# A GAT, GCN and LSTM block on one core: node tiles by parity, a reordered last round, and weight pieces spread over turns

### What is the reference?

```python
h = relu(layernorm(x))                      # x: (32, 256, 128) float32
x = x + gat(h, adj, W, a)                   # masked softmax attention over 256 nodes
h = relu(layernorm(x))
h = relu(adj @ (h @ Wg0 + bg0))             # GCN, twice
h = relu(adj @ (h @ Wg1 + bg1))
for p in range(1, 5):                       # windows of p consecutive nodes
    wins = h[:, :nw * p].reshape(B * nw, p, H)
    last = lstm_last(Wih[p-1], Whh[p-1], bih[p-1], bhh[p-1], wins)
    h[:, p-1::p] = last                     # the last node of each window is replaced
x = x + h
```

### Which lines change?

- The 128 nodes of a tile are no longer one half of a batch's 256 nodes but the even or the odd ones: partition p holds nodes 2p and 2p+1. The loads of `x` and of the adjacency matrices follow that (two nodes in one run of memory), the masks and the adjacency parts are written in the order even, odd, and a store writes every second node.
- A group of four tiles is named by (set of eight batches, parity, half of the set). With windows of four, the even nodes of a set are complete one step ahead of the odd ones. `SLOTS` places ten groups inside the last round, two of them in a step where a second PSUM bank is read out already; six follow behind the last gates, two of them summed on TensorE (`SUMMED`).
- In the last round the hidden-state joins of the step before the last come earlier, and the gates are computed in another order (I, G, O, F or F, O, I, G).
- Behind the gates, the first summed group and its copy on ScalarE stand ahead of the last tanh, the first transposed group and its add ahead of the last output of the LSTM.
- GpSimd splits one weight piece a turn from turn 7 on, and the three that remain behind the last turn. Before, turns 7, 10 and 13 had two pieces.

```diff
-    x_v = x.rearrange("b (u p) f -> p (b u) f", p=P)
-    out_v = out.rearrange("b (u p) f -> p (b u) f", p=P)
+    x_v = x.rearrange("b (p u) f -> p b (u f)", u=2)
+    out_v = out.rearrange("b (p u) f -> p b u f", u=2)
...
-        SUMMED = [8, 9, 15]
-        HALVED = [12, 13, 15, 14]
...
+        SLOTS = [[(0, 0, 0)], [(0, 0, 1)], [(0, 1, 0), (0, 1, 1)], [(1, 0, 0), (1, 0, 1)], [(1, 1, 0)], [(1, 1, 1)],
+                 [(2, 0, 0), (2, 0, 1)], []]
+        SUMMED = [(2, 1, 0), (2, 1, 1)]
+        HALVED = [(3, 1, 0), (3, 1, 1)]
+        TAIL = [(3, 0, 0), (3, 0, 1), (3, 1, 0), (3, 1, 1)]
+        ADDED = [g for slot in SLOTS for g in slot] + TAIL
+        TAIL_BANK = {(3, 0, 0): 0, (2, 1, 0): 1, (2, 1, 1): 2, (3, 0, 1): 3, (3, 1, 0): 4, (3, 1, 1): 5}
...
# GpSimd
-                for n_, piece in enumerate(pieces):
-                    if 7 + 3 * n_ // 4 == q:
-                        split_weights(*piece)
+                if q >= 7:
+                    split_weights(*pieces[q - 7])
+            for piece in pieces[PAIRS - 7:]:
+                split_weights(*piece)
             nc.gpsimd.nop().then_inc(wl_ok, 1)
...
# ScalarE
-            act.dma_start(adj_raw[:, :, :], adj.rearrange("(u p) n -> p u n", p=P)).then_inc(adj_in, 16)
+            act.dma_start(adj_raw[:, :, :], adj.rearrange("(p u) n -> p u n", u=2)).then_inc(adj_in, 16)
...
-            cell_tanh(len(ROUNDS) - 1, LAST - 1, 1)
-
-            for n_, q in enumerate(SUMMED):
+            for n_, g in enumerate(SUMMED):
+                if n_ == 1:
+                    cell_tanh(len(ROUNDS) - 1, LAST - 1, 1)
                 act.wait_ge(e_sum, n_ + 1)
...
# VectorE
-            nc.vector.tensor_scalar(adj_neg[:, :, :], adj_raw[:, :, :], 0.0, MASKED, ALU.is_equal, ALU.mult
+            nc.vector.tensor_scalar(even_odd(adj_neg), of_pairs(adj_raw), 0.0, MASKED, ALU.is_equal, ALU.mult
...
-                    ins = ins_of(to[:, :, :, 4 * q + k:N:12],
+                    first = P * (k % 2) + 2 * q + k // 2
+                    ins = ins_of(to[:, :, :, first:first + 6 * (RUNS[q] - 1) + 1:6],
...
+                        if (r, k, par) == (END, LAST - 1, 1):
+
+                            dve.wait_ge(c_lo[1], part_base[END] + LAST - 1)
+                            join(END, LAST - 2, 1)
                         cell(r, k, par)
-                        if p == LAST and k > 0:
+                        if p == LAST and k > 0 and (r, k) != (END, LAST - 1):
                             join(r, k - 1, par)
...
+                        if (r, k, par) == (END, LAST - 2, 0):
+                            dve.wait_ge(c_lo[0], part_base[END] + LAST - 1)
+                            join(END, LAST - 2, 0)
+
+            add(TAIL[0])
             result_h(END, 1)
-            for q in range(WITHIN, PAIRS):
-                if q not in SUMMED:
-                    add_pair(q)
+            for g in TAIL[1:]:
+                add(g)
...
# TensorE
+                        in_turn = gates
+                        if r == END and k > 0:
+                            in_turn = [I, G, O, F] if k == 1 else [F, O, I, G]
...
-            pe.wait_ge(c_act[0], a_total - 1)
-            residual(8)
             pe.wait_ge(c_h[0], h_total)
-            sum_pair(8)
-            residual(9)
-            sum_pair(9)
-            transpose_pair(10)
-            pe.wait_ge(d_out, WITHIN)
-            transpose_pair(11)
-            pe.wait_ge(c_act[1], a_total - 1)
-            residual(15)
+            residual(SUMMED[0])
+            sum_group(SUMMED[0])
+            pe.wait_ge(joined, 2)
+            transpose_group(TAIL[0])
+            residual(SUMMED[1])
+            sum_group(SUMMED[1])
+            transpose_group(TAIL[1])
             pe.wait_ge(c_h[1], h_total)
-            transpose_pair(12)
-            sum_pair(15)
-            transpose_pair(13)
-            transpose_pair(14)
+            transpose_group(TAIL[2])
+            transpose_group(TAIL[3])
```

More of the change, by code:

```diff
@@ L246, in preln_gat_gcn_lstm_kernel @@
         e_out = sem("e_out")
+        joined = sem("joined")
         stored = sem("stored")
@@ L289, in preln_gat_gcn_lstm_kernel, with added, bank_out, tiles_of @@
         END = len(ROUNDS) - 1
-        WITHIN = PAIRS // 2
-        SUMMED = [8, 9, 15]
-        HALVED = [12, 13, 15, 14]
[L299 to L310, removed]
+        SLOTS = [[(0, 0, 0)], [(0, 0, 1)], [(0, 1, 0), (0, 1, 1)], [(1, 0, 0), (1, 0, 1)], [(1, 1, 0)], [(1, 1, 1)],
[5 more added lines that the diff above has]
+        TAIL_BANK = {(3, 0, 0): 0, (2, 1, 0): 1, (2, 1, 1): 2, (3, 0, 1): 3, (3, 1, 0): 4, (3, 1, 1): 5}
+        def added(g):
+            if g in SUMMED:
+                return e_out, SUMMED.index(g) + 1
+            return d_out, ADDED.index(g) + 1
+        def bank_out(g):
+            for q, slot in enumerate(SLOTS):
+                if g in slot:
+                    k, par = divmod(q, 2)
+                    return 4 * par + F if k == 0 else 4 * (1 - par) + (I, G)[slot.index(g)]
+            return TAIL_BANK[g]
+        def tiles_of(g):
+            r8, u, h = g
+            b = 8 * r8 + 4 * h
+            return xs[:, :, :].rearrange("p (b u) f -> p b u f", u=2)[:, b:b + 4, u, :]
         def steps_of(r):
@@ L366, in preln_gat_gcn_lstm_kernel, with out_of, of_pairs, even_odd @@
         result_of = [result[:, i, :] for result in (result0, result1) for i in range(2)]
+        def out_of(g):
+            r8, u, h = g
+            b = 8 * r8 + 4 * h
+            return out_v[:, b:b + 4, u, :]
+        def of_pairs(a):
+            return a[:, :, :].rearrange("p u (r s) -> p u s r", s=2)
+        def even_odd(a):
+            return a[:, :, :].rearrange("p u (s r) -> p u s r", s=2)
         def wl(part, p, m):
@@ L376, in _ @@
             for (lo, cnt), arrived in zip(X_GROUPS, x_in):
-                sp.dma_start(xs[:, lo:lo + cnt, :], x_v[:, lo:lo + cnt, :]).then_inc(arrived, 16)
+                sp.dma_start(xs[:, lo:lo + cnt, :].rearrange("p (b u) f -> p b (u f)", u=2),
+                             x_v[:, lo // 2:(lo + cnt) // 2, :]).then_inc(arrived, 16)
             sp.dma_start(wraw[:, 0], w_ih_t).then_inc(lstm_w_in, 16)
@@ L387, in _, with store @@
             sp.dma_start(b1_row[:, :], b_gcn1.rearrange("(o f) -> o f", o=1).to_broadcast([P, D])).then_inc(gcn_w_in, 16)
[L390 to L398, removed]
+            def store(g, lo, hi):
+                sp.wait_ge(*added(g))
+                sp.dma_start(out_of(g)[:, lo:hi, :], tiles_of(g)[:, lo:hi, :]).then_inc(stored, 16)
+            for g in [g for slot in SLOTS for g in slot] + [(2, 1, 0), (3, 0, 0), (2, 1, 1), (3, 0, 1)]:
+                store(g, 0, 4)
+            for g in HALVED:
+                store(g, 0, 2)
             sp.wait_ge(stored, 16 * (PAIRS + len(HALVED)))
@@ L450, in _ @@
                     pool.wait_ge(adjT_in, 16)
-                    done(nc.gpsimd.tensor_copy(adjT_hi[:, :, :], adjT_raw[:, :, :]))
-                    nc.gpsimd.tensor_tensor(adjT_lo[:, :, :], adjT_raw[:, :, :], adjT_hi[:, :, :].bitcast(fp32),
+                    done(nc.gpsimd.tensor_copy(even_odd(adjT_hi), of_pairs(adjT_raw)))
+                    nc.gpsimd.tensor_tensor(even_odd(adjT_lo), of_pairs(adjT_raw), even_odd(adjT_hi).bitcast(fp32),
                                             ALU.subtract).then_inc(adjT_ok, 1)
@@ L479, in _ @@
             for part, placed in ((adjT_hi, adjP_hi), (adjT_lo, adjP_lo)):
-                by_t = part[:, :, 0:252].rearrange("p u (a q j) -> p u j q a", q=3, j=4)
                 for u in range(2):
-                    to = placed[:, u].rearrange("p (j m) -> p j m", j=4)
+                    from_t = part[:, u, :].rearrange("p (l r) -> p l r", l=2)
+                    by_t = from_t[:, :, 0:126].rearrange("p l (a q h) -> p h l q a", q=3, h=2)
+                    to = placed[:, u].rearrange("p (h l m) -> p h l m", h=2, l=2)
                     for q in range(3):
-                        nc.gpsimd.tensor_copy(to[:, :, RUN[q]:RUN[q] + 21], by_t[:, u, :, q, :].bitcast(fp32))
-                ins = nc.gpsimd.tensor_copy(placed.rearrange("p u (j m) -> p u j m", j=4)[:, :, :, 21],
-                                            part[:, :, 252:256].bitcast(fp32))
+                        nc.gpsimd.tensor_copy(to[:, :, :, RUN[q]:RUN[q] + 21], by_t[:, :, :, q, :].bitcast(fp32))
+                    ins = nc.gpsimd.tensor_copy(to[:, :, :, 21], from_t[:, :, 126:128].rearrange("p l h -> p h l").bitcast(fp32))
             done(ins)
@@ L536, in _ @@
             act.dma_start(wext[:, 1:D + 1], w_gat).then_inc(wext_in, 16)
-            act.dma_start(adj_raw[:, :, :], adj.rearrange("(u p) n -> p u n", p=P)).then_inc(adj_in, 16)
-            act.dma_start(adjT_raw[:, :, :], adj_t.rearrange("(u p) n -> p u n", p=P)).then_inc(adjT_in, 16)
+            act.dma_start(adj_raw[:, :, :], adj.rearrange("(p u) n -> p u n", u=2)).then_inc(adj_in, 16)
```

(100 more changed lines are left out.)

### Where does the old version spend its time?

How to read it: one execution, slowest core, us unless ns; L and a number is a source line. 1 busy time by engine, 2 the same in 40 slices (tenths; PEclk the granted TensorE clock), 3 DMA queues, 4 the chain that set the end, 5 groups by cost and what they waited for, 6 DMA issues and landing times.

```text
span 437.1 us, 7775 instructions
## 1 busy us (share of the span) xinstructions
PE 416.6 (95%) x2477; PEld 367.5 (84%) x2477; DVE 380.9 (87%) x995; ACT 300.5 (69%) x573; POOL 109.9 (25%) x206
## 2 busy tenths in 40 slices
PE   7689999979899999999999999999999999999995
PEld 6477888869899899898788888999999988887884
DVE  5899999997799999999788878888878789888995
ACT  3779999964676757666777776776767755575552
POOL 4578340423679696740000000000000000000000
PEclk9989999999999999999999999999999999999999
DMA  8920000000000000000000000000000000012116
GB/s 241 328 89 1 1 3 0 0 1 0 2 0 1 1 0 0 0 0 2 1 1 0 0 1 0 1 1 1 0 1 0 2 0 2 0 38 59 49 48 194
DMA packets 14213, 11.74 MB, mean 27 GB/s; under 512 B 995, under 2 KB 12390, under 8 KB 13926
## 3 DMA queue, kind: packets, MB, share of 16 engines
q1 hardware_dynamic: 12118, 10.18, 7.7%
q10 hardware_dynamic: 2064, 1.18, 1.0%
HBM read 7.16 MB, written 4.19 MB: 26 GB/s over the span
## 4 chain that ended last, share of the span: by engine, by line
PE 67%; DVE 21%; issue 3%; ACT 3%; POOL 3%; DMA 1%; DVEq 1%; ACTq 0%; POOLq 0%
PE ps L1100 41%; PE ps L1243 12%; PE ps L1247 6%; DVE score L792 5%; DVE score L758 4%; DVE xs L806 3%; PE ps L1159 2%; DVE stats L707 2%; DVE stats L748 2%; PE ps L1080 1%; POOL v_norm L515 1%; ACT work L667 1%; PE ps L1190 1%; DMA a<-in_a_gat 1%; PE ps L1025 1%
## 5 line engine op out<-in xcount | busy, mean ns | idle before, releaser
L667 ACT ACTIVATE work<-ps,bl 128x512 f32<-128x512 f32 (+2 forms) x204 | 111.2, 628 | 26.6 <-PE ps L1247 19.3
L1100 PE MATMUL ps<-h_hi,wl_hi 128*128 128x512 f32 (+3 forms) x252 | 93.8, 372 | 2.0 <-DVE h_lo L855 1.0
L1100 PE MATMUL ps<-h_hi,wl_lo 128*128 128x512 f32 (+3 forms) x252 | 92.8, 368 | 0.0
L1100 PE MATMUL ps<-h_lo,wl_hi 128*128 128x512 f32 (+3 forms) x252 | 92.7, 368 | 0.0
L657 ACT ACTIVATE work<-work 128x512 f32<-128x512 f32 (+2 forms) x56 | 31.5, 571 | 45.4 <-DVE work L967 34.6
L1100 PEld LDWEIGHTS ps<-h_hi,wl_hi 128*128 128x128 f32 x252 | 47.4, 188 | 10.3 <-issue 2.3
L1100 PEld LDWEIGHTS ps<-h_lo,wl_hi 128*128 128x128 f32 x252 | 47.4, 188 | 6.6
L515 POOL TENSOR_SCALAR v_norm<-xs,scale,shift 128x128 f32<-128x128 f32 x64 | 42.8, 681 | 39.3 <-DVE s_lo L893 32.9
L1100 PEld LDWEIGHTS ps<-h_hi,wl_lo 128*128 128x128 f32 x252 | 47.5, 188 | 5.7
L1243 PE MATMUL ps<-s_hi,wl_hi 128*128 128x512 f32 (+2 forms) x144 | 51.7, 362 | 0.0
L1243 PE MATMUL ps<-s_hi,wl_lo 128*128 128x512 f32 (+2 forms) x144 | 51.2, 358 | 0.0
(11 more groups left out here) (144 smaller groups left out, 937.2 us busy)
## 6 DMA issues: line engine op xcount, KB each, us to landing
result<-xs SPq DMA_DIRECT2D x12, 256.0 KB, 2.3
work<-in_w_ih_t SPq DMA_DIRECT2D x1, 1024.0 KB, 10.4
work<-in_w_hh_t SPq DMA_DIRECT2D x1, 1024.0 KB, 9.5
xs<-in_x SPq DMA_DIRECT2D x2, 256.0 KB, 3.8
xs<-in_x SPq DMA_DIRECT2D x1, 512.0 KB, 5.4
result<-xs SPq DMA_DIRECT2D x4, 128.0 KB, 2.5
result<-xs ACTq DMA_DIRECT2D x4, 128.0 KB, 2.8
adj_raw<-in_adj ACTq DMA_DIRECT2D x1, 256.0 KB, 6.9
```

The source lines that it names most:

```text
L667: nc.scalar.activation(lw[:, par, g, 0:cols], ps[:, 4 * par + g, 0:cols], ACT.Tanh if g == G else ACT.Sigmoid, bias=bl[:, (p - 1) * GATES ...
L1100: ins = nc.tensor.matmul(dst, a, b, start=start and n_ == 0, stop=stop and n_ == 2)
```

### How long did it take before?

| | us |
|---|---|
| median of 3 runs | 438.68 (438.50 to 439.16) |
| the profiled execution, its own time | 438.85 |
| its span, first to last instruction | 437.1 |
| TensorE (PE) busy in the span | 416.6 (95%) |
| VectorE (DVE) busy | 380.9 (87%) |
| ScalarE (ACT) busy | 300.5 (69%) |
| GpSimd (POOL) busy | 109.9 (25%) |

### What was predicted before the run?

TensorE was taken to work without a gap in the GCN stage, and the DMA to be the limit behind the last adds. Gains of 0.6 + 1.9 = 2.5 us gave 436.2 us, range 435.0 to 437.5.

### What happened to the run time?

Run time went down by 0.52%.

| | before | after |
|---|---|---|
| median, us | 439.83 (22 runs, 438.50 to 441.15) | 437.12 (22 runs, 436.48 to 439.18) |
| profiled execution, its own time, us | 438.85 | 436.52 |
| its span, us | 437.1 | 434.7 |
| TensorE busy, us | 416.6 | 414.9 |
| VectorE busy, us | 380.9 | 381.7 |

The ratio of the times is 0.9948, with a 95% interval of 0.9937 to 0.9959: the kernel became about 0.5% faster, 2.3 us. The span of the profiled execution shrank by 2.4 us. The executions of either kernel fall into two groups, before 11 at 438.50 to 439.48 us and 11 at 440.17 to 441.15, after 15 at 436.48 to 437.48 and 7 at 438.08 to 439.18; so the median before is higher than that of the three runs shown above, and the two medians lie 2.7 us apart; what separates the groups is not shown, and both profiled executions belong to the lower ones.

A forecast was written before the change was run, and what follows sets the result against it.

The forecast's parts named there:

- The end: Behind the last gates: six groups to store, not eight, DMA the limit; adds about 1.4 us earlier, stores end 1.9 earlier.
- The extra transposes: In the last LSTM round: two more transposes, one of them delaying the gates by 0.44 us.
- the tanh: Behind the last gates: the tanh, now behind a copy on ScalarE, loses part of the gain; no separate size given.
- The weight pieces: GCN stage: one piece a turn on GpSimd removes 0.6 us; the three left over come where no one waits yet.
- the cost of a second piece: GCN stage: a second piece makes GpSimd's refill of the normalised tile late, about 0.3 us in each of two turns.
- The loads and the strided masks: Loads with longer rows and strided masks: said to lie off the path; no gain entered in the sum.
- The way to slower: Final stores: rows of one parity halve the rate to about 142 GB/s, ending near 440.5 us; chance of slower 0.05.

### Why the prediction's sum held although two of its steps did not

**The end: right, and the main cause of the measured gain.** Of the 2.4 us by which the profiled span shrank, 1.9 us arose in and behind the last LSTM round: the main cause is that six groups in place of eight are left to transpose, add and store behind the last gates. It was forecast that the last adds come 1.4 us earlier and the stores end 1.9 us earlier, for this reason and because the DMA limits the end. Counted from a common point in the last round (which the changed kernel passed 0.51 us earlier), the adds ended 1.40 us earlier and the span 1.89 us earlier. With two groups put back behind the gates, and all else as changed, the adds ended 0.25 us later and the span 1.0 us later, with stores at 280 to 289 GB/s up to 434 us: about half of the 1.9 us hangs on these two groups. The other half comes with the new order (0.35 us of it inside the round, as told below) and with one group less that TensorE sums with its residual; no run took these apart.

The extra transposes were to delay the round by 0.44 us; it became 0.49 us longer (41.60 us from its first product to its last gate, in place of 41.11). That this is so near is in part luck: with the two groups out of it again the round took 40.76 us, so they cost it 0.84, and the new order of the round gave 0.35 back.

**One reason for the tanh was wrong.** A part of the gain was to be lost to the last tanh, which now stands behind a copy on ScalarE. The copy ended at 427.03 us, and the tanh began at 427.22, 0.19 us after it, released by VectorE's sum. What came later was VectorE: in the last step it makes the product of input gate and candidate from 425.11 us in place of 424.37, behind the join that was put ahead of it. The last transposes then waited 0.3 us for VectorE's last output; 2.2 less 0.44 less 1.4 had left about 0.36 for this loss, so the size was near and the cause another.

**The weight pieces: the step that failed.** The forecast was 0.6 us for one piece a turn, with the three left-over pieces behind the last turn, "where no one waits for them yet". The turns with two pieces in the kernel before had cost more than was counted, 1.32 us (0.74 for the first, left out of the sum as the start of the stage, though it comes five turns behind the first second-layer matmuls; 0.27 and 0.31 for the others). But the left-over pieces gave 1.37 us back. No one waits for their result; VectorE runs beside them and is slowed. Its three operations on the way to the next matmuls took 3.78 us in place of 1.92 while GpSimd split the pieces, and the two turns of TensorE there took 7.48 and 5.60 us in place of 6.52 and 5.19. With the spread pieces alone in the old kernel the time did not move (ratio 1.0005, 0.9986 to 1.0024). With the three pieces put into turns 1 to 3, where GpSimd idles, the loss was gone: 435.70 us against 437.12, and the two turns took 6.52 and 5.19 us. So the net of this part was nothing, not 0.6 us.

The reason given for the cost of a second piece, that GpSimd comes late to refill the normalised tile, fails in the two turns that were counted. Rows of one of them, kernel before:

```profile
158.31 1.11 DVE L893 SCALAR_TENSOR_TENSOR s_lo<-v_norm,s_hi 128x512 fp32r<-128x512 f32 x1
159.59 3.37 POOL L515 TENSOR_SCALAR v_norm<-xs,scale,shift 128x128 f32<-128x128 f32 x4 [0.72 <-DVE s_lo L893]
```

GpSimd was done with both pieces and waited 0.72 us for VectorE to free the tile. VectorE was late: its last read of the tile took 1.11 us beside the second piece, against 0.67 in the next turn, with one piece. What the second piece cost and what the left-over pieces gave back have the same cause, by these traces.

The Trainium skill, "SBUF — State Buffer", section "Who interferes with whom", says that a port pair is shared by VectorE and GpSimd and that a VectorE instruction with two SBUF inputs, or one in a two-port mode, which a cast can enter, contends with GpSimd's. The traces agree: behind the last turn the products and differences of two SBUF tiles went from 0.82 to 1.80 us (three of them) and from 0.67 to 1.10, the cast from 0.43 to 0.88, while the difference that reads one operand from PSUM, beside the same GpSimd work, stayed at 0.68 us. It is the rule that would have foretold the loss: a piece of GpSimd work has a price wherever VectorE is on the path, even if nobody waits for the piece.

**The loads and the strided masks: the other step that failed.** They were set down as off the path, worth nothing. The changed kernel reached the GCN stage 0.54 us earlier, before any of the moved weight pieces. Of this the loads account for 0.19 us at most in the pair of traces compared: by so much the first scores came earlier, and the lead stayed at about 0.2 up to 41 us. Since a partition now holds two neighbouring nodes, the rows of the input's load are 1 KB in place of 512 bytes, the six loads are issued in 7.75 us in place of 11.39, and the first tiles reached VectorE at 3.96 in place of 4.18 us. What the loads are worth from execution to execution stays open: a second trace with the old layout, that of the spread pieces alone, had its first scores 0.64 us later than the first one, while the three traces with the new layout and six loads lie within 0.02 us.

With rows of 512 bytes restored, in twice as many loads, the kernel took 439.35 us; with as many loads but long rows 436.83. That shows that the row length can matter, and not what it is worth in the plain change: in the execution that was traced, the longest of its ten, VectorE waited 2.48 us for its second group of tiles and TensorE's granted clock fell to 0.50 for about 6 us, neither of which the kernel before has there, with its six loads in short rows.

The larger part of the lead arose between 45 and 47 us, some 20 us behind the last of the loads. Two small operations of VectorE, kernel before:

```profile
45.50 0.33 DVE L766 SCALAR_TENSOR_TENSOR low<-m,wh 128x4 f32<-128x4 f32 x1
46.10 0.54 DVE L770 SCALAR_TENSOR_TENSOR ebias<-m,low 128x4 f32<-128x4 f32 x1
```

They ran beside GpSimd's split of the first weight piece (from 45.42 us). In the changed kernel they took 0.15 and 0.20 us: GpSimd, which needs 3.87 us in place of 3.59 to place the adjacency parts in their new order, began that split at 45.48, behind the first of the two. From the turn's first score operation to its second it is 0.80 and 0.81 us in the two traces with the old order and 0.47 or 0.48 in all five with the new one, which makes 0.33 us. So the strided adjacency parts did touch the path, by moving GpSimd's work against VectorE's; this is read from the traces, and no run changed it alone. The lead was 0.75 us then, and 0.2 of it was lost again by 76 us, which was not traced further.

**The way to slower did not come.** Stores of every second node were feared at half the rate, 142 GB/s. They ran at 282. (By the forecast's own figures, 11 us in place of 5.5, that way would have ended near 441.7 us, not 440.5.)

In sum 2.5 us were forecast and 2.4 came in the profiled span: 0.6 + 1.9 on paper, and in the trace 0.5 from the start, nothing from the pieces, and 1.9 from the end. That the sum held is luck: a gain of 0.6 us that did not come was made up by one of 0.5 us that had been put at nothing.

### What carries over to other kernels?

Work moved off GpSimd's critical turns is not free because nobody waits for it: look at what VectorE does in the stretch where it lands, and put it where VectorE is not on the path. When the last engine is done and the DMA still runs full, count the bytes that become ready late, and move whole stores ahead: here two groups of 256 KB moved the end by 1.0 us, and the adds by only 0.25. Before a load is called off the path, look at the first wait for it and at the time that its issue takes (here 11.39 us for six loads in rows of 512 bytes, 7.75 in rows of 1 KB). When a kernel gains at its start, follow the lead from event to event before it is put down to the first thing that changed: here most of it arose where two engines no longer met.

### What did the runs show of the hardware that was not expected?

The rate of the loads goes with the length of the rows even at 512 bytes. The stretch from 6 to 12 us, one row each from the kernels before, with short rows, after, and with twice the loads (last column GB/s):

```profile
6.00:12.00 6.00, 5.29 (x27) 4.28 (x26) 4.49 (x31) 3.78 (x9) 4.18 (x6) 1.00 1.09 307
```

```profile
6.00:12.00 6.00, 2.79 (x16) 2.16 (x15) 3.81 (x25) 2.51 (x6) 2.11 (x4) 0.83 1.14 312
```

```profile
6.00:12.00 6.00, 5.31 (x27) 4.27 (x27) 4.55 (x31) 3.78 (x9) 3.93 (x5) 1.00 1.01 342
```

```profile
6.00:12.00 6.00, 3.72 (x26) 2.80 (x25) 4.70 (x31) 3.79 (x10) 2.20 (x5) 1.00 1.08 363
```

With 512 byte rows the queues moved 307 and 312 GB/s, with longer ones 342 and 363, all of them at a DMA share of about one; the other loads of the start share this stretch. The Trainium skill, "DMA: Bandwidth & Descriptors", section "Specifications", sets the smallest transfer for line rate at 512 bytes; here doubling that still brought 11% (307 to 342) and 16% (312 to 363), and the measurement decides.
